# Cross attention over 257 keys: three chunks of 86 against two of 128 with the last key mixed in apart

## The chip, the cores and the metric

One core of a Trainium2 chip runs the whole program. The metric is device time in microseconds for one execution, from the first to the last instruction and the little around them; runs are compared by their medians. TensorE is written PE in the profile, VectorE DVE, ScalarE ACT, GpSimd POOL and SyncE SP.

## What is computed

A transformer of two blocks on x (128 sequences of 32 tokens, 128 features). The change touches one of its six parts, the cross attention of the second block, with a residual around it:

```
x = x + xattn(layernorm(x), ctx)          # ctx: 128 sequences of 257 keys, 128 features
qh = rope(q @ Wq.T), kh = rope(k @ Wk.T)  # 16 heads of 8
scores = qh kh^T / sqrt(8) + attn_mask    # 32 x 257 per head and sequence
scores = where(key_padding_mask, -1e9, scores)
out = softmax(scores) @ (v @ Wv.T)        # then heads joined, @ Wo.T
```

Everything is float32.

## The kernel before

`stage_cross_attention` works through 32 tiles (NT) of 128 tokens. A tile has four sequences (BT = 4); one sequence of a tile is called a **unit** here, u = 4t + j. In a unit the 16 heads form four groups of four (G = 4): a group's scores are 128 rows (4 heads x 32 queries) by 257 keys. The keys are padded to 258 = 3 x 86 (NJ = 3 chunks, JC = 86, JP = 258), since a transpose gives at most 128 rows.

Each engine has its own program, written out by hand, and runs it strictly in its order; counters (semaphores) join them. The loops over tiles are `steps(engine, NT, body)`. In TensorE's body, unit j holds: `scores` of unit u (L2016, eight matmuls of two passes, 32-row shape); `p_transpose` of groups 0 and 1 of the unit before (L2073); `kk`, the keys of the unit after (L2025); `p_transpose` of group 2; `o` of two units before, which spreads the reciprocal sums over rows (L2035) and multiplies values and probabilities (L2040, 32-column shape); `p_transpose` of group 3; `v`, the values of the unit before (L2047). At the end of the second unit of a tile comes the x transpose of the next tile (L2053), of the third its queries (L2058, L2059), of the fourth the output projection of the tile before (L2065). Every float32 matmul stands in the trace as two passes, a transpose as one.

VectorE adds masks and takes the least score (`least`, L2297, one per group), turns the keys by cosine and sine (L2286, L2287), copies the transposed groups 2 and 3 out of PSUM (L2304), takes the reciprocal (L2310), and normalises the output of two units before: `o_keep` (L2315) multiplies the product in PSUM by `nb`, the spread 1/sum that ScalarE has copied out (`n_copy`, L2176). Scores of a unit wait until all four maskings of the unit before are done, since they write the same four banks:

```python
wait(pe, s_masked, G * u)
```

ScalarE takes the exponentials (L2169) and copies transposed groups 0 and 1 (L2183) and the values (L2161). GpSimd makes what the next tile needs, in this order: `keep_mask` (L2218, L2219, L2221), `add_mask` (L2233), `keep_ctx` (L2227, the context without padded keys), `rotate_q` (L2237) and `spread_q` (L2242, the query blocks). The next tile's key product waits for `ck_ready` from `keep_ctx`, and its scores for `q_spread`:

```python
pe.wait_ge(q_spread, t + 1)
```

Three PSUM banks go round as a ring for all results that are not scores or keys (`unit_bank`), and a step that reuses a bank waits for whoever read it last; `o_keep` is one of those readers.

## Time and profile before

| | |
|---|---|
| median of 3 runs | 2471.78 us (2469.35 to 2474.32) |
| the profiled execution | 2464.36 us, its span 2462.7 us |
| busy share of the span | PE 91%, DVE 64%, ACT 54%, POOL 41% |
| cross attention in the span | from about 1133 to 1815 us; full TensorE clock from 1153 us on |

The rows of the trace come in a section below. A timeline row names start, duration, engine, line, operation, output<-inputs and the number of merged instructions; in brackets, how long the engine sat idle before it and what ended that. A matmul's modelled end lies about 0.16 us behind the start of the next, so lengths of steps on TensorE are read from start to start.

### The profile page before, as it was taken

What the parts mean: (1) busy time and instruction counts of PE and PEld (TensorE: products, weight loads), DVE (VectorE), ACT (ScalarE), POOL (GpSimd) and SP (SyncE); (2) the same over time, 40 slices, a digit from 0 to 9 for tenths busy, and PEclk for the clock granted to TensorE, in tenths of its full rate; (3) what the DMA queues carried; (4) which work ended last, traced back from release to release, by engine and by line L of the source; (5) the groups of instructions that cost most, each with busy time, mean ns of one, the idle gap of its engine ahead of it and who ended that gap; (6) DMA issues with size and microseconds to landing.
All of it is one profiled execution on the core that took longest, in us unless ns stands there. A gap on an engine that the chain in (4) does not pass through costs nothing. (4 is left out here: it accounts for less than half of the span.)

```text
span 2462.7 us, 90206 instructions
## 1 busy us (share of the span) xinstructions
PE 2248.3 (91%) x32612; PEld 1707.5 (69%) x32613; DVE 1585.3 (64%) x4583; ACT 1336.3 (54%) x3729; POOL 1020.0 (41%) x924
## 2 busy tenths in 40 slices
PE   5989999987999879997999999999979999979994
PEld 3657777764888757775777777777756656666892
DVE  4567777764877543335777777777756766654442
ACT  3555555556777443333777777777755555542331
POOL 0023333322777400003555555555516666634115
PEclk9999999997999669998999999999989999989997
DMA  5630000000000000000111110111131000000112
GB/s 139 174 123 2 0 0 0 0 1 1 0 0 0 0 1 1 0 0 25 35 33 32 32 32 32 32 32 32 52 127 35 0 0 0 0 1 32 41 43 73
DMA packets 38094, 71.62 MB, mean 29 GB/s; under 512 B 6128, under 2 KB 26480, under 8 KB 37360
## 3 DMA queue, kind: packets, MB, share of 16 engines
q1 hardware_dynamic: 34672, 63.55, 8.5%
q0 software_dynamic: 3328, 6.82, 0.9%
q8 instruction: 59, 0.97, 0.2%
q14 instruction: 35, 0.29, 0.0%
HBM read 60.91 MB, written 9.44 MB: 29 GB/s over the span
## 5 line engine op out<-in xcount | busy, mean ns | idle before, releaser
L2297 DVE CUSTOM_DVE_ANT_0 xat_scores<-bank,xat_mask_b 128x257 f32<-128x257 f32 x512 | 212.5, 423 | 96.8 <-PE bank L2016 90.5
L2169 ACT ACTIVATE xat_scores<-xat_scores,xat_least 128x257 f32<-128x257 f32 x512 | 257.4, 503 | 12.1 <-DVE xat_least L2297 12.1
L2073 PE MATMUL bank<-ident,xat_scores 128*86 128x128 f32 x1536 | 240.4, 280 | 0.0
L2073 PEld LDWEIGHTS bank<-ident,xat_scores 128*86 128x86 f32 x1536 | 157.7, 122 | 83.5 <-ACT xat_scores L2169 40.9
L982 POOL TENSOR_TENSOR gqa_rnorm<-gqa_norm_min,gqa_minus_half 128x12 f32<-128x12 f32 x64 | 145.9, 2279 | 103.7 <-DVE gqa_norm_min L1059 103.7
L2183 ACT ACTIVATE xat_p_T<-bank 86x384 f32<-86x384 f32 x256 | 122.7, 480 | 121.8 <-PE bank L2073 121.8
L629 POOL TENSOR_TENSOR lin_q_softmax<-lin_q_exp,lin_q_rsum 128x512 f32<-128x512 f32 x64 | 66.8, 1043 | 246.0 <-DVE lin_q_rsum L685 246.0
L1599 DVE SCALAR_TENSOR_TENSOR X<-bank,expert_shares,X 128x128 f32 (+1 forms) x256 | 72.0, 343 | 149.0 <-PE bank L1564 149.0
L1585 ACT ACTIVATE moe_gelu<-bank 128x512 f32<-128x512 f32 x128 | 76.5, 597 | 145.7 <-PE bank L1556 145.7
L1323 POOL TENSOR_TENSOR bat_scores<-bat_scores,bat_max 128x512 f32<-128x512 f32 x128 | 131.9, 1041 | 55.8 <-DVE bat_max L1355 54.1
L1564 PEld LDWEIGHTS bank<-moe_w,moe_gelu 128*128 128x128 f32 x1024 | 124.2, 192 | 30.1 <-issue 18.7
L1207 PEld LDWEIGHTS bank<-bat_v_ones,bat_p_T 128*128 128x128 f32 x1024 | 128.6, 197 | 23.7 <-ACT bat_p_T L1273 23.5
L2304 DVE COPY xat_p_T<-bank 86x384 f32<-86x384 f32 x256 | 139.9, 546 | 0.6 <-PE bank L2073 0.6
L1350 DVE TENSOR_TENSOR bat_scores<-bank,bat_causal_add 128x512 f32<-128x512 f32 x128 | 87.7, 686 | 66.7 <-PE bank L1189 60.2
L1207 PE MATMUL bank<-bat_v_ones,bat_p_T 128*128 128x9 f32 x1024 | 129.9, 254 | 0.0
L1556 PE MATMUL bank<-ln_T,moe_w 128*128 (+1 forms) x256 | 122.2, 601 | 5.9 <-PEq L1440 5.9
L1564 PE MATMUL bank<-moe_w,moe_gelu 128*128 128x128 f32 x1024 | 124.5, 275 | 0.0
L2227 POOL TENSOR_TENSOR xat_ctx_kept<-xat_keep,xat_ctx_T 128x1028 f32<-128x1028 f32 x32 | 70.1, 2192 | 110.6 <-DMA xat_ctx_T<-in_ctxT 110.6
L2040 PE MATMUL bank<-xat_p_T,xat_v 86*32 86x128 f32 x3072 | 107.6, 272 | 0.0
L2047 PE MATMUL bank<-xat_w_v,xat_ctx_T 128*86 128x128 f32 x768 | 104.8, 273 | 0.5 <-DVE xat_p_T L2304 0.5
L2252 POOL MEMSET xat_scores<- 128x1 f32 x8 | 0.3, 99 | 249.3 <-POOLq L108 249.3
L2016 PE MATMUL bank<-xat_k_cos,xat_q_blocks 32*128 32x257 f32 x1024 | 92.7, 431 | 8.5 <-DVE xat_least L2297 4.3
(295 smaller groups left out, 5989.0 us busy)
## 6 DMA issues: line engine op xcount, KB each, us to landing
glu_ctx_N<-in_ctxN SPq DMA_DIRECT2D x32, 576.0 KB, 4.4
xat_ctx_T<-in_ctxT SPq DMA_DIRECT2D x32, 516.0 KB, 3.5
xat_pad<-in_xat_pad SPq DMA_DIRECT2D x32, 128.5 KB, 3.3
expert_w<-in_glx_w SPq DMA_DIRECT2D x1, 4096.0 KB, 14.4
slot_rows<-gqa_zero_rows SPq DMA_DIRECT2D x1, 2560.0 KB, 11.4
slt_rows<-slot_rows SPq DMA_DIRECT2D x40, 64.0 KB, 1.8
slot_results<-slt_y POOLq DMA_DIRECT2D x40, 64.0 KB, 1.8
moe_w<-in_moe_w SPq DMA_DIRECT2D x2, 1024.0 KB, 5.9
```

The lines of the kernel that those rows point to most:

```text
L982: pool.tensor_tensor(rn[h][:, :], sm[h][:, :], half_neg[:, :], ALU.pow).then_inc(rnorm, 1)
L1207: m = pe.matmul(pO[:, o:o + V1], pt[g][:, i * P:(i + 1) * P], va[slot][:, g, :], start=True, stop=True)
L1323: pool.tensor_tensor(sx[g][:, :, :], sx[g][:, :, :], spread(mx[g][:, :], P), ALU.subtract).then_inc(s_shifted, 1)
L1556: pe.matmul(pH[e % 2][c][:, :], w1[:, e, c * P:(c + 1) * P], k.LT[:, ts(b, TB), :], start=True, stop=True).then_inc(h_made, 1)
L1564: m = pe.matmul(pY[e % 2][:, i * D:(i + 1) * D], ge[e % 2][:, c, i * P:(i + 1) * P], w2[:, e, c, :], start=(c == 0), stop=(c == NF - 1))
L2040: m = pe.matmul(dst[r, OC], va[j % 2][:, c, r], pt[j % 2][g][:, c * P:(c + 1) * P], start=(c == 0), stop=(c == NJ - 1))
L2047: m = pe.matmul(dst[0:JC, c * P:(c + 1) * P], cT[slot][:, j, c * JC:(c + 1) * JC], wv[:, :], start=True, stop=True)
L2073: m = pe.transpose(dst[0:JC, c * P:(c + 1) * P], sx[j % 2][g][:, c * JC:(c + 1) * JC], k.ident[:, :])
L2169: act.activation(sx[j % 2][g][:, 0:J], sx[j % 2][g][:, 0:J], ACT.Exp, bias=mn[j % 2][g][:, 0:1], scale=-1.0, accum_out=sm[j % 2][:, g:g + ...
L2183: act.activation(pt[j % 2][g][:, :], unit_bank(*at)[0:JC, 0:NJ * P], ACT.Copy).then_inc(pa_copied, 1)
L2297: dve.tensor_tensor_reduce(sx[j % 2][g][:, 0:J], pS[g][:, 0:J], mb[slot][:, j, :], 1.0, BIG, ALU.add, ALU.min, mn[j % 2][g][:, 0:1]).then_ ...
L2304: dve.tensor_copy(pt[j % 2][g][:, :], unit_bank(*at)[0:JC, 0:NJ * P]).then_inc(pd_copied, 1)
```

## The change

The keys are split as 257 = 2 x 128 + 1 (NC = 2). Transposes, value products and output products do two chunks of 128. The last key is treated apart. For its probability, `v` has four more matmuls per unit which spread column 256 of the unnormalised probabilities over the 32 rows of each head group, as the reciprocal sums are spread, into a third block of the values' bank; ScalarE copies the three blocks together. For its values, one small matmul per tile (in `v` of j = 0) makes them for all four sequences as columns of four, and ScalarE copies them to `vl`. On VectorE `o_mix` stands where `o_keep` stood: product in PSUM plus spread probability times the value as a per-row scalar, into `om`. The multiplication by 1/sum, still called `o_keep`, goes to GpSimd. `nb` and `om` have two buffers. Waits on `o_kept` for a free bank become waits on `o_mixed`; the projection still waits for `o_kept`. The eight memsets of the padding column go. Score buffers are now free after the spread (`v_made`) instead of after the transposes. GpSimd's order is written anew, with `read_pad` split off `keep_mask` and `keep_ctx` ahead of `add_mask`.

```diff
+    NC, LAST = 2, J - 1
...
-        va = [sb(f"v{i}", [JC, NJ, P]) for i in range(2)]
-        sx = [[sb(f"scores{i}_{g}", [P, JP]) for g in range(G)] for i in range(2)]
+        va = [sb(f"v{i}", [P, NC + 1, P]) for i in range(2)]
+        vl = [sb(f"v_last{i}", [P, BT]) for i in range(2)]
+        sx = [[sb(f"scores{i}_{g}", [P, J]) for g in range(G)] for i in range(2)]
         mn = [[sb(f"least{i}_{g}", [P, 1]) for g in range(G)] for i in range(2)]
         sm = [sb(f"p_sum{i}", [P, G]) for i in range(2)]
         rs = [sb(f"p_rsum{i}", [P, G]) for i in range(2)]
-        pt = [[sb(f"p_T{i}_{g}", [JC, NJ * P]) for g in range(G)] for i in range(2)]
-        nb = sb("rsum_of_row", [P, QH, S])
+        pt = [[sb(f"p_T{i}_{g}", [P, NC * P]) for g in range(G)] for i in range(2)]
+        nb = [sb(f"rsum_of_row{i}", [P, QH, S]) for i in range(2)]
+        om = [sb(f"o_mixed{i}", [P, QH, S]) for i in range(2)]
...
+        VC, PC, LC = slice(0, NC * P), slice(NC * P, (NC + 1) * P), slice((NC + 1) * P, (NC + 1) * P + BT)
...
-                for c in range(NJ):
+                for c in range(NC):
                     for g in range(G):
                         r = slice(32 * g, 32 * g + 32)
                         m = pe.matmul(dst[r, OC], va[j % 2][:, c, r], pt[j % 2][g][:, c * P:(c + 1) * P],
-                                      start=(c == 0), stop=(c == NJ - 1))
+                                      start=(c == 0), stop=(c == NC - 1))
                 m.then_inc(no_made, 1)
 
             def v(t, slot, j, at):
                 dst = unit_bank(*at)
-                for c in range(NJ):
-                    m = pe.matmul(dst[0:JC, c * P:(c + 1) * P], cT[slot][:, j, c * JC:(c + 1) * JC], wv[:, :],
-                                  start=True, stop=True)
+                if j == 0:
+                    pe.matmul(dst[:, LC], wv[:, :], cT[slot][:, :, LAST], start=True, stop=True)
+                for c in range(NC):
+                    pe.matmul(dst[:, c * P:(c + 1) * P], cT[slot][:, j, c * P:(c + 1) * P], wv[:, :],
+                              start=True, stop=True)
+                for g in range(G):
+                    m = pe.matmul(dst[32 * g:32 * g + 32, PC], sx[j % 2][g][:, LAST:J].broadcast_to([P, 32]),
+                                  k.ident[:, :], start=True, stop=True)
...
-                for c in range(NJ):
-                    m = pe.transpose(dst[0:JC, c * P:(c + 1) * P], sx[j % 2][g][:, c * JC:(c + 1) * JC], k.ident[:, :])
+                for c in range(NC):
+                    m = pe.transpose(dst[:, c * P:(c + 1) * P], sx[j % 2][g][:, c * P:(c + 1) * P], k.ident[:, :])
...
-                    pe.wait_ge(const_set, 2 * G)
...
                         if j == 1:
-                            wait(pe, o_kept, u - 2)
+                            wait(pe, o_mixed, u - 2)
...
                     if j == 3 and not first:
-                        pe.wait_ge(o_kept, u - 1)
+                        pe.wait_ge(o_mixed, u - 1)
                         y(t - 1, 1 - slot, (j, XX))
...
                 wait(act, no_made, u - 1)
-                act.activation(va[j % 2][:, :, :], unit_bank(*at)[0:JC, 0:NJ * P].rearrange("p (c f) -> p c f", f=P),
+                wait(act, o_mixed, u - 1)
+                if j == 0:
+                    act.activation(vl[slot][:, :], unit_bank(*at)[:, LC], ACT.Copy).then_inc(vl_copied, 1)
+                act.activation(va[j % 2][:, :, :], unit_bank(*at)[:, 0:PC.stop].rearrange("p (c f) -> p c f", f=P),
                                ACT.Copy).then_inc(v_copied, 1)
...
                 act.wait_ge(no_made, u + 1)
-                wait(act, o_kept, u)
-                act.activation(nb[:, :, :], unit_bank(*at)[:, RC].rearrange("p (h q) -> p h q", q=S),
+                wait(act, o_kept, u - 1)
+                act.activation(nb[j % 2][:, :, :], unit_bank(*at)[:, RC].rearrange("p (h q) -> p h q", q=S),
                                ACT.Copy).then_inc(n_copied, 1)
 
...
-                act.activation(pt[j % 2][g][:, :], unit_bank(*at)[0:JC, 0:NJ * P], ACT.Copy).then_inc(pa_copied, 1)
+                act.activation(pt[j % 2][g][:, :], unit_bank(*at)[:, 0:NC * P], ACT.Copy).then_inc(pa_copied, 1)
...
+            def o_keep(t, slot, j):
+                u = BT * t + j
+                pool.wait_ge(o_mixed, u + 1)
+                pool.wait_ge(n_copied, u + 1)
+                wait(pool, y_made, t - 1)
+                pool.tensor_tensor(os_[slot][:, :, j, :], om[j % 2][:, :, :], nb[j % 2][:, :, :],
+                                   ALU.mult).then_inc(o_kept, 1)
+
+            def read_pad(t, slot):
                 pool.wait_ge(pad_landed[slot], 16 * (half(t, slot) + 1))
                 pool.sem_inc(pool_waited, 1)
                 pool.tensor_scalar(keep[:, :, :], pad[slot][:, :, :], -1.0, 1.0, ALU.mult, ALU.add).then_inc(kept, 1)
                 pool.tensor_scalar(mp[:, :, :], pad[slot][:, :, :], PADDED, 0.0, ALU.mult, ALU.add).then_inc(padded, 1)
+
+            def keep_mask(t, slot):
...
-                    for i in range(2):
-                        for g in range(G):
-                            pool.memset(sx[i][g][:, J:JP], 0.0).then_inc(const_set, 1)
...
+                if not first:
+                    o_keep(t - 1, 1 - slot, 2)
+                if not last:
+                    read_pad(t + 1, 1 - slot)
+                if not first:
+                    o_keep(t - 1, 1 - slot, 3)
                 if not last:
                     keep_mask(t + 1, 1 - slot)
+                o_keep(t, slot, 0)
+                if not last:
+                    keep_ctx(t + 1, 1 - slot)
                     add_mask(t + 1, 1 - slot)
-                    keep_ctx(t + 1, 1 - slot)
                     rotate_q(t + 1)
+                o_keep(t, slot, 1)
+                if not last:
                     spread_q(t + 1, 1 - slot)
+                if last:
+                    o_keep(t, slot, 2)
+                    o_keep(t, slot, 3)
             steps(pool, NT, body)
...
-                wait(dve, t_made, n - 2 * G + 1)
+                wait(dve, v_made, u - 1)
...
-                dve.tensor_copy(pt[j % 2][g][:, :], unit_bank(*at)[0:JC, 0:NJ * P]).then_inc(pd_copied, 1)
+                dve.tensor_copy(pt[j % 2][g][:, :], unit_bank(*at)[:, 0:NC * P]).then_inc(pd_copied, 1)
...
-            def o_keep(t, slot, j, at):
-                dve.wait_ge(n_copied, BT * t + j + 1)
-                wait(dve, y_made, t - 1)
-                dve.tensor_tensor(os_[slot][:, :, j, :], unit_bank(*at)[:, OC].rearrange("p (h q) -> p h q", q=S),
-                                  nb[:, :, :], ALU.mult).then_inc(o_kept, 1)
+            def o_mix(t, slot, j, at):
+                u = BT * t + j
+                dve.wait_ge(n_copied, u + 1)
+                dve.wait_ge(vl_copied, t + 1)
+                wait(dve, o_kept, u - 1)
+                dve.scalar_tensor_tensor(out=om[j % 2][:, :, :], in0=va[j % 2][:, NC, :].rearrange("p (h q) -> p h q", q=S),
+                                         scalar=vl[slot][:, j:j + 1],
+                                         in1=unit_bank(*at)[:, OC].rearrange("p (h q) -> p h q", q=S),
+                                         op0=ALU.mult, op1=ALU.add).then_inc(o_mixed, 1)
...
                     if more:
-                        o_keep(*two, (j, NO))
+                        o_mix(*two, (j, NO))
```

On TensorE, the first unit of a tile within the loop, from its scores to the spread of 1/sum. Before:

```order
L2016 MATMUL bank<-xat_k_cos,xat_q_blocks 128x257 x4
L2016 MATMUL bank<-xat_k_sin,xat_q_blocks 128x257 x4
L2073 MATMUL bank<-ident,xat_scores_0 86x128 x3
L2073 MATMUL bank<-ident,xat_scores_1 86x128 x3
L2025 MATMUL bank<-xat_ctx_kept,xat_w_k 128x257
L2073 MATMUL bank<-ident,xat_scores_2 86x128 x3
L2035 MATMUL bank<-ident,xat_p_rsum 32x128 x4
```

Now:

```order
L2021 MATMUL bank<-xat_k_cos,xat_q_blocks 128x257 x4
L2021 MATMUL bank<-xat_k_sin,xat_q_blocks 128x257 x4
L2083 MATMUL bank<-ident,xat_scores_0 128x128 x2
L2083 MATMUL bank<-ident,xat_scores_1 128x128 x2
L2030 MATMUL bank<-xat_ctx_kept,xat_w_k 128x257
L2083 MATMUL bank<-ident,xat_scores_2 128x128 x2
L2040 MATMUL bank<-ident,xat_p_rsum 32x128 x4
```

The transposed probabilities come in two blocks of 128 keys for each group instead of three of 86. The same unit from the last matmul of the output product to the scores of the next unit. Before:

```order
L2040 MATMUL bank<-xat_p_T_3,xat_v 32x128
L2073 MATMUL bank<-ident,xat_scores_3 86x128 x3
L2047 MATMUL bank<-xat_w_v,xat_ctx_T 86x128 x3
L2016 MATMUL bank<-xat_k_cos,xat_q_blocks 128x257 x4
L2016 MATMUL bank<-xat_k_sin,xat_q_blocks 128x257 x4
```

Now:

```order
L2045 MATMUL bank<-xat_p_T_3,xat_v 32x128
L2083 MATMUL bank<-ident,xat_scores_3 128x128 x2
L2054 MATMUL bank<-xat_w_v,xat_ctx_T 128x128 x2
L2057 MATMUL bank<-ident,xat_scores_0 32x128
L2057 MATMUL bank<-ident,xat_scores_1 32x128
L2057 MATMUL bank<-ident,xat_scores_2 32x128
L2057 MATMUL bank<-ident,xat_scores_3 32x128
L2021 MATMUL bank<-xat_k_cos,xat_q_blocks 128x257 x4
L2021 MATMUL bank<-xat_k_sin,xat_q_blocks 128x257 x4
```

Four spreads of the last key's probability (`bank<-ident,xat_scores`, 32 rows each) stand between the values and the next scores.

GpSimd, the steps of one tile (its body at L2213). Before:

```order
L2218 TENSOR_SCALAR xat_keep<-xat_pad 128x1028
L2219 TENSOR_SCALAR xat_mask_pad<-xat_pad 128x1028
L2221 TENSOR_TENSOR xat_mask_kept<-xat_keep,xat_mask_negated 128x1028
L2233 TENSOR_TENSOR xat_mask_b<-xat_mask_kept,xat_mask_pad 128x1028
L2227 TENSOR_TENSOR xat_ctx_kept<-xat_keep,xat_ctx_T 128x1028
L2237 TENSOR_TENSOR xat_q_rotated<-xat_q_products 128x256
L2242 TENSOR_TENSOR xat_q_blocks<-xat_q_rotated,xat_head_in_group 128x1024
```

Now:

```order
L2232 TENSOR_TENSOR xat_o<-xat_o_mixed,xat_rsum_of_row 128x4x32
L2238 TENSOR_SCALAR xat_keep<-xat_pad 128x1028
L2239 TENSOR_SCALAR xat_mask_pad<-xat_pad 128x1028
L2232 TENSOR_TENSOR xat_o<-xat_o_mixed,xat_rsum_of_row 128x4x32
L2243 TENSOR_TENSOR xat_mask_kept<-xat_keep,xat_mask_negated 128x1028
L2232 TENSOR_TENSOR xat_o<-xat_o_mixed,xat_rsum_of_row 128x4x32
L2249 TENSOR_TENSOR xat_ctx_kept<-xat_keep,xat_ctx_T 128x1028
L2255 TENSOR_TENSOR xat_mask_b<-xat_mask_kept,xat_mask_pad 128x1028
L2259 TENSOR_TENSOR xat_q_rotated<-xat_q_products 128x256
L2232 TENSOR_TENSOR xat_o<-xat_o_mixed,xat_rsum_of_row 128x4x32
L2264 TENSOR_TENSOR xat_q_blocks<-xat_q_rotated,xat_head_in_group 128x1024
```

Four normalisations (`xat_o`) stand between the steps for the next tile. The third belongs to the first unit of the running tile, the fourth to its second; the first two are of the tile before. The context product and the mask sum have changed places.

## Rows read from the trace of the kernel before

**Rows 1.** Busy times of one tile of the stage; columns: stretch, length, each engine
```profile
1460.62:1481.32 20.70, 20.60 (x285) 16.46 (x285) 16.07 (x61) 14.65 (x50) 11.44 (x7) 1.00 0.10 32
```

**Rows 2.** Timeline of TensorE, same tile: start us, us, engine, line, operation
```profile
1465.55 0.72 PE L2016 MATMUL bank<-xat_k_cos,xat_q_blocks 32*128 32x257 f32 x8
...
1470.75 0.72 PE L2016 MATMUL bank<-xat_k_cos,xat_q_blocks 32*128 32x257 f32 x8
...
1475.41 1.06 PE L2065 MATMUL bank<-xat_w_out_of_head,xat_o 128*128 128x128 f32 x8
1476.40 0.72 PE L2016 MATMUL bank<-xat_k_cos,xat_q_blocks 32*128 32x257 f32 x8
...
1477.48 0.86 PE L2073 MATMUL bank<-ident,xat_scores 128*86 128x128 f32 x6
1478.17 0.60 PE L2025 MATMUL bank<-xat_ctx_kept,xat_w_k 128*128 128x257 f32 x2
1478.61 0.49 PE L2073 MATMUL bank<-ident,xat_scores 128*86 128x128 f32 x3
1479.03 0.42 PE L2035 MATMUL bank<-ident,xat_p_rsum 128*32 128x128 f32 x8
1479.27 0.84 PE L2040 MATMUL bank<-xat_p_T,xat_v 86*32 86x128 f32 x24
1480.04 0.53 PE L2073 MATMUL bank<-ident,xat_scores 128*86 128x128 f32 x3
1480.41 0.82 PE L2047 MATMUL bank<-xat_w_v,xat_ctx_T 128*86 128x128 f32 x6
1481.32 0.72 PE L2016 MATMUL bank<-xat_k_cos,xat_q_blocks 32*128 32x257 f32 x8
```

**Rows 3.** Timeline of VectorE, a tile's first unit (same columns)
```profile
1478.22 0.43 DVE L2297 CUSTOM_DVE_ANT_0 xat_scores<-bank,xat_mask_b 128x257 f32<-128x257 f32 x1
...
1478.81 0.43 DVE L2286 TENSOR_TENSOR xat_k_cos<-bank,xat_cos_k 128x257 f32<-128x257 f32 x1 [0.16 <-PE bank L2025]
...
1479.48 0.54 DVE L2304 COPY xat_p_T<-bank 86x384 f32<-86x384 f32 x1
1479.95 0.41 DVE L2297 CUSTOM_DVE_ANT_0 xat_scores<-bank,xat_mask_b 128x257 f32<-128x257 f32 x1
...
1480.49 0.29 DVE L2315 TENSOR_TENSOR xat_o<-bank,xat_rsum_of_row 128x128 f32<-128x128 f32 x1
1480.84 0.43 DVE L2297 CUSTOM_DVE_ANT_0 xat_scores<-bank,xat_mask_b 128x257 f32<-128x257 f32 x1
```

**Rows 4.** Timeline of ScalarE, same unit: the copy of 1/sum
```profile
1480.18 0.28 ACT L2176 ACTIVATE xat_rsum_of_row<-bank 128x128 f32<-128x128 f32 x1 [0.29 <-PE bank L2040]
```

**Rows 5.** Timeline of GpSimd, same tile (same columns)
```profile
1464.04 2.19 POOL L2227 TENSOR_TENSOR xat_ctx_kept<-xat_keep,xat_ctx_T 128x1028 f32<-128x1028 f32 x1 [3.54 <-DMA xat_ctx_T<-in_ctxT]
1471.63 0.73 POOL L2237 TENSOR_TENSOR xat_q_rotated<-xat_q_products 128x256 f32<-128x256 f32 x1 [5.40 <-DVE xat_q_products L2279]
1472.43 1.89 POOL L2242 TENSOR_TENSOR xat_q_blocks<-xat_q_rotated,xat_head_in_group 128x1024 f32<-128x1024 f32 x1
...
1478.90 2.38 POOL L2233 TENSOR_TENSOR xat_mask_b<-xat_mask_kept,xat_mask_pad 128x1028 f32<-128x1028 f32 x1 [0.16 <-POOL xat_mask_kept L2221]
```

**Rows 6.** Groups by line, whole kernel: count | busy us, mean ns of one | idle before
```profile
L1599 DVE SCALAR_TENSOR_TENSOR X<-bank,expert_shares,X 128x128 f32 (+1 forms) x256 | 72.0, 343 | 149.0 <-PE bank L1564 149.0
...
L352 DVE COPY glu_ctx_T<-bank 128x258 f32<-128x258 f32 x64 | 24.9, 418 | 9.1 <-PE bank L253 8.8
...
L622 POOL TENSOR_TENSOR X<-X,lin_b_out 128x128 f32 x28 | 13.4, 478 | 0.0
```

**Rows 7.** Busy times of two other stretches; the timeline of TensorE in the second
```profile
1137.00:1147.00 10.00, 4.38 (x20) 2.30 (x20) 8.33 (x9) 0.41 (x1) 8.30 (x6) 0.50 0.21 81
2228.50:2250.00 21.50, 19.15 (x86) 11.51 (x85) 13.74 (x38) 4.18 (x7) 7.94 (x8) 1.00 0.06 22
...
2240.35 1.16 PE L1711 MATMUL bank<-shared_w,glx_gh 128*128 128x128 f32 x8 [2.15 <-DVE glx_gh L1832]
```

More of the change, by code:

```diff
@@ L1959, in stage_cross_attention @@
         RC, OC = slice(0, P), slice(P, 2 * P)
-        next_loaded, const_set, wo_ready = sem("next_weights_loaded"), sem("constants_set"), sem("w_out_masked")
+        VC, PC, LC = slice(0, NC * P), slice(NC * P, (NC + 1) * P), slice((NC + 1) * P, (NC + 1) * P + BT)
+        next_loaded, wo_ready = sem("next_weights_loaded"), sem("w_out_masked")
         landed = [sem("ctx_landed0"), sem("ctx_landed1")]
@@ L1972, in stage_cross_attention @@
         recip, no_made, n_copied, o_kept = sem("recip_done"), sem("o_made"), sem("rsum_copied"), sem("o_kept")
+        o_mixed, vl_copied = sem("o_mixed"), sem("last_v_copied")
         y_made, added = sem("y_made"), sem("residual_chain")
@@ L2122, in body @@
                     if j == 1 and not last:
-                        wait(pe, o_kept, u - 1)
+                        wait(pe, o_mixed, u - 1)
                         x_transpose(t + 1, 1 - slot, (j, XX))
                     if j == 2 and not last:
-                        wait(pe, o_kept, u - 1)
+                        wait(pe, o_mixed, u - 1)
                         q(t + 1, 1 - slot, (j, XX))
                     if j == 3 and not first:
-                        pe.wait_ge(o_kept, u - 1)
+                        pe.wait_ge(o_mixed, u - 1)
                         y(t - 1, 1 - slot, (j, XX))
@@ L2144, in body @@
                     v(t, slot, 3, (0, VV))
-                    pe.wait_ge(o_kept, u - 1)
+                    pe.wait_ge(o_mixed, u - 1)
                     o(t, slot, 3, (0, XX))
@@ L2214, in _ @@
         def _(pool):
-            def keep_mask(t, slot):
+            def o_keep(t, slot, j):
[6 more added lines that the diff above has]
+            def read_pad(t, slot):
                 pool.wait_ge(pad_landed[slot], 16 * (half(t, slot) + 1))
@@ L2364, in body @@
                     t_copy(t, slot, 3, 2, (0, T2))
-                    o_keep(t, slot, 2, (0, NO))
+                    o_mix(t, slot, 2, (0, NO))
                     t_copy(t, slot, 3, 3, (0, T3))
                     reciprocal(t, slot, 3)
-                    o_keep(t, slot, 3, (0, XX))
+                    o_mix(t, slot, 3, (0, XX))
                     add(t, (1, T1))
```

## The prediction

> **What bounds the kernel now.** I read the cross-attention stage alone (the change touches nothing else), and in it one tile out of the loop: first the busy times, then TensorE's timeline, then the engines that it waits for. Over the 20.70 us of that tile TensorE is busy for 20.60, VectorE 16.07, ScalarE 14.65, GpSimd 11.44 [rows 1]. So TensorE's own instructions set the period of a tile; the others follow it. The timeline shows how a unit (one sequence of the tile) is made [rows 2]: with S for the start of its scores, the units start at 1460.62 (second of the tile; the stretch of [rows 1] begins with it), 1465.55 (third), 1470.75 (fourth), 1476.40 (first of the next tile) and 1481.32, so they last 4.93, 5.20, 5.65 and 4.92 us. A unit's common part is 1.08 scores, 0.69 six transposes, 0.44 keys, 0.42 three transposes, 0.24 spread of 1/sum, 0.77 output product, 0.37 three transposes and (the unit that ends in the output projection: up to the row at 1475.41 all goes the same) 0.65 values: 4.66. What is left, 0.27, 0.54 and 0.99, is the x transpose, the queries and the output projection. Only the first unit has slack: 4.66 and a switch of 0.09 (below) make 4.75, and it took 4.92, since its successor's scores waited for the last masked scores of VectorE, 0.48 after their start at 1480.84 [rows 3]. That wait is next in line once TensorE is faster.
>
> **What a pass costs.** Six transposes take 0.69 and three 0.37, so one more costs 0.11 with 86-column weights [rows 2]. With 128-column weights eight passes of the projection take 0.99 up to the next scores, 0.11 each without the switch. The width of the weights costs nothing; the number of passes counts. Three transposes ahead of the 32-column matmuls take 0.42 instead of 0.33: 0.09 for the change of tile shape, and 0.04 more before the second transpose after one (0.37 for three).
>
> **TensorE, per unit.** Removed: 4 of 12 transposes, 0.44; a third of the output product (8 of 24 passes that run four at a time: two rounds of 0.11), 0.22; 2 of 6 value passes, 0.21. Added: eight passes that spread key 257's probability, like the 0.24 of the spread of 1/sum, and a switch of shape ahead of them, 0.09. Common part: 4.66 - 0.87 + 0.33 = 4.12. Where a 128-wide step follows (x transpose, queries, projection), switching back costs 0.13. Once per tile, in the second unit, two 128-wide passes for the last keys' values, 0.23. TensorE's own need is then 4.21, 4.12+0.13+0.27+0.23=4.75, 4.79 and 5.24, together 18.99 instead of 20.53.
> The Trainium skill, TensorEngine Tiling (Array Packing), section Key Properties, says that changing the tiling mode drains the array. It speaks against the spread, which adds a change per unit; the 0.09 of [rows 2] agrees, and without it the four needs would be about 0.2 less each and the result below about 0.2 us per tile less.
>
> **VectorE's loop, first unit.** From S, before: second masking at 1.82, cos keys at 2.41 (waits for the key product), copy of the third transposed block at 3.08, third masking at 3.55, output at 4.09, fourth masking at 4.44, next scores at 4.92 [rows 3]. After: the keys come 0.22 earlier, so the cos product follows the second masking (1.82 and its 0.43) at 2.22; copy at 2.89; a copy of 256 columns instead of 384 is 0.13 shorter (0.55 us now, and 418 ns for 258 columns elsewhere [rows 3, 6]): third masking at 3.23. The output waits for ScalarE's copy of 1/sum, which ended at 1480.46 [rows 4], or 4.06 after S, and depends on the output product, now 0.55 earlier (0.22 + 0.11 + 0.22): 3.52. So o_mix starts at 3.64, right behind the masking. It is a three-operand form; I price it by the 343 ns of the expert accumulation against 0.29 before [rows 3, 6]: done at 3.98. Fourth masking at 4.04, next scores at 4.52. That is above TensorE's 4.21, so the first unit lasts 4.52; the others stay TensorE's. ScalarE's copies shrink too; it has 6 us of 20.7 idle and stays hidden. The nine waits that now name o_mixed find it at the place on VectorE where o_kept was, so nothing there gets later.
> If that were all, a tile would last 4.52+4.75+4.79+5.24 = 19.30 instead of 20.70.
>
> **GpSimd's new place in the loop.** Before, GpSimd ran nearly a tile ahead: the context product started when its transfer landed (1464.04), and the queries, the last thing that the next tile's scores need, waited for VectorE only (1471.63) and were ready at 1474.32, 2.1 us ahead of the scores at 1476.40 [rows 2, 5]. Its idle times ahead of those two, 3.54 and 5.40 us, show how far it was ahead. Now its queue holds o_keep(t, 0) ahead of the context product of tile t+1. That step waits for o_mix(t, 0), which VectorE issues two units later, in unit 3. Behind it stand, in order, the context product, the mask sum, the rotation, o_keep(t, 1) and the spread of the queries. From S of unit 3 (I write u3): o_mix done 3.98, hand-over 0.08 (GpSimd's spacing between dependent steps, 1471.63+0.73 to 1472.43), o_keep 0.47 (128x128 on GpSimd, 478 ns [rows 6]), context product 2.19, mask sum 2.38, rotation 0.75, o_keep 0.47 (its o_mix is done at 4.79+3.98 = 8.77 or a little later, earlier than GpSimd gets there), spread 1.89 [rows 5], and 0.07 between each, 0.08 to TensorE: 3.98+0.08+0.47+2.19+2.38+0.75+0.47+1.89+0.35+0.08 = 12.64. TensorE wants the context product at u3+4.79+1.55 = 6.34 and gets it at 6.8: it waits 0.5 in unit 4. It then wants the queries at 4.79+0.5+5.24 = 10.53 and gets them at 12.64: it waits 2.1. **A tile lasts 4.52 + 4.75 + 12.64 = 21.91 us, 1.21 more than before.** TensorE's saving is not lost, it is turned into a wait.
>
> **Sum.** 31 tiles wait for queries from the loop: 31 x 1.21 = 37.5. The last has no successor and gains 1.4; the end of the stage pays 0.6 for two GpSimd steps between o_mix and the projection. The eight memsets and their wait go, at nothing: TensorE's start waits far longer for other loads. Net +37 us. The profiled execution took 2464.4 (span 2462.7), so its successor would take 2501; the median of the three runs is 2471.8, 7.4 above the profiled one, and against it I expect **2508 us**.
>
> **Bounds.** Two things have no row before. The three-operand mix with a per-row scalar: from 0.29 (the plain product) to 0.43 (masking, the longest form with PSUM), 0.1 either way in the chain. GpSimd's product that writes 4x32 pieces: from 0.36 to 0.73 (half and all of the 256-element rotation [rows 5]), and it stands twice in the chain: -0.2 to +0.5. The switch between shapes in the new place: 0 to 0.2, twice ahead of u3: -0.2 to +0.2. That gives 21.4 to 22.7 for a tile, or 2492 to 2532.
>
> **Rivals.**
> *GpSimd does not bind; faster.* If its chain were over by u3+10.0, the tile would last 19.3 and the time would be 2471.8 - 32 x 1.4 + 0.6 = 2428. For it speaks the busy share, 11.44 of 20.70, with 1.9 more to come: there is room in sum. Against it: the work stands behind a late wait. It decides at 12.64 - 10.0 = 2.6 us less chain; break-even is 1.2 us less. No row is off by so much, yet a mistake of mine about when o_mix(t, 0) is issued (a unit earlier would give it) would do it. Chance 0.10, and 0.03 that it comes out within 5 us of no change.
> *The clock falls in the new waits.* With TensorE idle 2 us in each tile it may be granted 1.2 GHz instead of 2.4 for a stretch. At the stage's start, with waits of 2.5 and 3.9 us, the clock was at half; yet in the shared expert stage it stayed at full through a wait of 2.15 us among dense work [rows 7]. Were a unit per tile at half speed, its 4.1 us of TensorE would double: 31 x 4 = 124, about 2630. Chance 0.05. [...]
> *VectorE and GpSimd slow one another.* The Trainium skill, Perfetto Trace Analysis, section Optimizing Scalar/DVE Operations, warns that they share an SBUF read port, so that moving work between them might not help. In this stage the GpSimd products already ran beside a VectorE busy for 16.07 of 20.70 us, so that is in the durations used. Chance 0.04 that 1 us per tile more comes of it: 2540.
>
> **How the numbers follow.** Forecast and its bounds 0.78, the port 0.04, the clock 0.05, even 0.03, faster 0.10. What this kernel's measurement can tell from no change is 0.2%, 5 us. Slower by more: 0.78+0.04+0.05 = 0.87. The range 2480 to 2540 holds the forecast with its bounds, a chain 0.4 us shorter still, and the port; outside are the clock, faster and even, 0.18.
>
> **What would show it.** Right: scores of a tile's first unit start about 21.9 us apart; among the longest waits a new one of TensorE on GpSimd's query blocks, about 2 us, 31 times, and a short one on the context product; GpSimd's waits on the transfer are gone, and it waits for o_mix instead; the unit's common part is near 4.1; units 1 to 3 of a tile last 4.5 to 4.8. Wrong: no such wait and a period of 19.3; or the same wait but a clock below 1.00 in the stage; or o_mix(t, 0) earlier than unit 3. If the common part is 4.5 or more, passes with wider weights cost more than I took.

## The result and the profile after

The changed kernel took 2489.32 us (median of 4 runs, 2488.18 to 2492.93), the kernel before 2470.57 us on the same chips: ratio 1.0081, interval 1.0066 to 1.0095. The change made the program slower by 19 us. The profiled execution spans 2488.5 us. The prediction said 2508, in a range from 2480 to 2540: the direction and the cause came out, the size was half of what was forecast. One run of e1 below (2751.6 us), one of e2 (4735.0 us) and one of the kernel before beside e5 to e8 (3806.3 us) fell in a slower state and are left out of medians and ratios.

The busy times of one tile, from the scores of its first unit to those of the next tile's first (stretch, length, then busy us and instructions of TensorE's matmuls, its weight loads, VectorE, ScalarE and GpSimd, then the granted clock as a share of full speed, the DMA share and GB/s):

```profile
1469.28:1490.76 21.48, 20.02 (x264) 14.58 (x264) 15.42 (x60) 14.23 (x50) 13.05 (x11) 1.00 0.09 31
```

Against [rows 1], TensorE is busy 20.02 of 21.48 us instead of 20.60 of 20.70, so 1.46 us are idle where 0.10 were, and they sit in one place. Its timeline (a tile's third, fourth and next first and second unit, read by the rows of the cosine scores):

```profile
1478.63 0.71 PE L2021 MATMUL bank<-xat_k_cos,xat_q_blocks 32*128 32x257 f32 x8
...
1482.02 0.68 PE L2054 MATMUL bank<-xat_w_v,xat_ctx_T 128*128 128x128 f32 x4
1482.62 0.42 PE L2057 MATMUL bank<-ident,xat_scores 128*32 128x128 f32 x8
1482.98 0.49 PE L2068 MATMUL bank<-xat_xT,xat_w_q 128*128 128x128 f32 x2
...
1483.62 0.72 PE L2021 MATMUL bank<-xat_k_cos,xat_q_blocks 32*128 32x257 f32 x8
...
1485.35 0.70 PE L2030 MATMUL bank<-xat_ctx_kept,xat_w_k 128*128 128x257 f32 x2
...
1487.87 0.43 PE L2057 MATMUL bank<-ident,xat_scores 128*32 128x128 f32 x8
1488.23 1.16 PE L2075 MATMUL bank<-xat_w_out_of_head,xat_o 128*128 128x128 f32 x8
1490.76 0.72 PE L2021 MATMUL bank<-xat_k_cos,xat_q_blocks 32*128 32x257 f32 x8 [1.37 <-POOL xat_q_blocks L2264]
...
1495.10 0.72 PE L2021 MATMUL bank<-xat_k_cos,xat_q_blocks 32*128 32x257 f32 x8
...
1499.94 0.72 PE L2021 MATMUL bank<-xat_k_cos,xat_q_blocks 32*128 32x257 f32 x8
```

The units that [rows 2] showed at 4.93, 5.20, 5.65 and 4.92 us now last 4.84 (second, 1495.10 to 1499.94), 4.99 (third), 7.14 (fourth) and 4.34 (first). Up to the output projection (4.61 us after its start) the fourth is no longer than forecast; then, at about 1489.4, TensorE has nothing left and starts the next scores only at 1490.76, 1.37 us of it put down to GpSimd's query blocks. GpSimd's timeline of the same tile says why:

```profile
1482.62 0.46 POOL L2232 TENSOR_TENSOR xat_o<-xat_o_mixed,xat_rsum_of_row 128x128 f32<-128x128 f32 x1 [2.18 <-DVE xat_o_mixed L2349]
1483.04 2.19 POOL L2249 TENSOR_TENSOR xat_ctx_kept<-xat_keep,xat_ctx_T 128x1028 f32<-128x1028 f32 x1
1485.18 2.38 POOL L2255 TENSOR_TENSOR xat_mask_b<-xat_mask_kept,xat_mask_pad 128x1028 f32<-128x1028 f32 x1
1487.51 0.74 POOL L2259 TENSOR_TENSOR xat_q_rotated<-xat_q_products 128x256 f32<-128x256 f32 x1
1488.20 0.47 POOL L2232 TENSOR_TENSOR xat_o<-xat_o_mixed,xat_rsum_of_row 128x128 f32<-128x128 f32 x1
1488.61 1.90 POOL L2264 TENSOR_TENSOR xat_q_blocks<-xat_q_rotated,xat_head_in_group 128x1024 f32<-128x1024 f32 x1
```

In [rows 5] the context product started when its transfer had landed, at 1464.04, and the query blocks were done 2.1 us early. Now the context product stands behind the normalisation at 1482.62, which starts 3.99 us into unit 3, right behind VectorE's mix:

```profile
1481.84 0.42 DVE L2329 CUSTOM_DVE_ANT_0 xat_scores<-bank,xat_mask_b 128x257 f32<-128x257 f32 x1
...
1482.19 0.35 DVE L2349 SCALAR_TENSOR_TENSOR xat_o_mixed<-xat_v,xat_v_last,bank 128x128 f32<-128x128 f32 x1
1482.48 0.43 DVE L2329 CUSTOM_DVE_ANT_0 xat_scores<-bank,xat_mask_b 128x257 f32<-128x257 f32 x1
```

From there GpSimd works without a gap until 1490.51, and TensorE's scores follow at 1490.76. The view of the waits, 1150 to 1820 us (who waited <- for whom: us in total, times, longest):

```profile
POOL xat_o L2232 <- DVE xat_o_mixed L2349: 261.3, 93, 9.9
...
PEld bank L2021 <- issue: 48.6, 35, 2.6
...
PE bank L2021 <- POOL xat_q_blocks L2264: 39.5, 29, 2.4
...
PEld bank L2030 <- issue: 6.3, 28, 0.2
...
PE bank L2021 <- issue: 2.5, 2, 1.3
```

TensorE waits ahead of the first scores in all 31 tiles: 29 times the view names the query blocks (1.3 to 1.4 us, 2.4 in the first tile), twice it names nothing ("issue", 1.3 and 1.2 us). The row of the weight loads (PEld) shows the same waits a second time, since the loads for these scores wait too. GpSimd's own longest wait went from the transfer and the query products to the mix. The groups that answer to the priced steps (busy us, and mean ns of one behind the comma):

```profile
L2336 DVE COPY xat_p_T<-bank 128x256 f32<-128x256 f32 x256 | 107.0, 418 | 0.2 <-PE bank L2083 0.2
...
L2232 POOL TENSOR_TENSOR xat_o<-xat_o_mixed,xat_rsum_of_row 128x128 f32<-128x128 f32 x128 | 58.6, 458 | 274.8 <-DVE xat_o_mixed L2349 274.8
...
L2349 DVE SCALAR_TENSOR_TENSOR xat_o_mixed<-xat_v,xat_v_last,bank 128x128 f32<-128x128 f32 x128 | 44.5, 348 | 4.6 <-ACT xat_rsum_of_row L2188 3.3
```

Over the 30 periods between first units, read off the starts of the cosine scores, the mean was 20.74 us before and is 21.33 now: 30 x 0.59 = 17.7 us. The first tile, which begins at a granted clock of 1.2 GHz, is 1.8 us longer; the last, which waits for nobody, is 1.2 shorter up to its last scores. Together that is 18.3 us of the 19. The two profiled executions differ by 25.8 us; the other 7.5 lie ahead of these tiles and behind them, where the kernels are the same.

### The profile page after: what moved, and what is told of

The parts are those of the page before. It is cut to its first block and busy times, and to the rows that moved or that the text cites. A ratio compares the mean times of both kernels' runs of the same rounds, so it can differ in the third digit from the quotient of the medians.

```text
span 2488.5 us, 88806 instructions
## 1 busy us (share of the span) xinstructions
PE 2232.9 (90%) x31908; PEld 1648.5 (66%) x31909; DVE 1560.3 (63%) x4583; ACT 1319.7 (53%) x3761; POOL 1070.9 (43%) x1044
## 5 line engine op out<-in xcount | busy, mean ns | idle before, releaser
L2329 DVE CUSTOM_DVE_ANT_0 xat_scores<-bank,xat_mask_b 128x257 f32<-128x257 f32 x512 | 207.1, 424 | 129.9 <-PE bank L2021 129.2
L2083 PE MATMUL bank<-ident,xat_scores 128*128 128x128 f32 x1024 | 189.1, 287 | 0.0
L2195 ACT ACTIVATE xat_p_T<-bank 128x256 f32<-128x256 f32 x256 | 96.4, 377 | 158.8 <-PE bank L2083 158.8
L2232 POOL TENSOR_TENSOR xat_o<-xat_o_mixed,xat_rsum_of_row 128x128 f32<-128x128 f32 x128 | 58.6, 458 | 274.8 <-DVE xat_o_mixed L2349 274.8
L2083 PEld LDWEIGHTS bank<-ident,xat_scores 128*128 128x128 f32 x1024 | 115.9, 141 | 81.1 <-issue 48.1
L2336 DVE COPY xat_p_T<-bank 128x256 f32<-128x256 f32 x256 | 107.0, 418 | 0.2 <-PE bank L2083 0.2
L2181 ACT ACTIVATION_READ_ACCUMULATOR xat_scores<-xat_scores,xat_least 128x1 f32 x512 | 97.6, 191 | 0.0
L1273 ACT ACTIVATE bat_p_T<-bank 128x512 f32<-128x512 f32 x128 | 76.4, 597 | 31.7 <-PE bank L1197 30.4
```

The source lines that it names most:

```text
L2083: m = pe.transpose(dst[:, c * P:(c + 1) * P], sx[j % 2][g][:, c * P:(c + 1) * P], k.ident[:, :])
L2181: act.activation(sx[j % 2][g][:, 0:J], sx[j % 2][g][:, 0:J], ACT.Exp, bias=mn[j % 2][g][:, 0:1], scale=-1.0, accum_out=sm[j % 2][:, g:g + ...
L2195: act.activation(pt[j % 2][g][:, :], unit_bank(*at)[:, 0:NC * P], ACT.Copy).then_inc(pa_copied, 1)
L2329: dve.tensor_tensor_reduce(sx[j % 2][g][:, 0:J], pS[g][:, 0:J], mb[slot][:, j, :], 1.0, BIG, ALU.add, ALU.min, mn[j % 2][g][:, 0:1]).then_ ...
L2336: dve.tensor_copy(pt[j % 2][g][:, :], unit_bank(*at)[:, 0:NC * P]).then_inc(pd_copied, 1)
```

## The experiments

The theory (A): the cost is where GpSimd's waits stand in its queue. The rivals: (B) the work that GpSimd took over, by its length or by contention with VectorE; (C) TensorE's wider steps and the spread eat their own saving. "Period" is the mean over 30 tiles, from the same rows as above, and the units are given from the first to the fourth of a tile. The edits are shown shortened. Those of e1 to e3 start from the changed kernel, that of e4 from the kernel before, those of e5 to e7 from e1, e8 from e7 and e9 from e8.

### e1: the same steps, in an order that waits late

```diff
-                if not first: o_keep(t - 1, .., 3)
-                if not last:  keep_mask
-                o_keep(t, slot, 0)
-                if not last:  keep_ctx, add_mask, rotate_q
-                o_keep(t, slot, 1)
-                if not last:  spread_q
+                if not last:  keep_mask
+                if not first: o_keep(t - 1, .., 3)
+                if not last:  keep_ctx, add_mask
+                o_keep(t, slot, 0)
+                if not last:  rotate_q, spread_q
+                o_keep(t, slot, 1)
```

> The changed kernel with the same work on GpSimd in another order: the two normalisations of the running tile stand behind the context product and mask sum, and behind the query spread. Theory A (the place of the waits in GpSimd's queue sets the period): the wait of TensorE on the query blocks goes; the units keep 4.43, 4.83, 4.99 us and the fourth takes 5.60, so 19.85 us per tile instead of 21.34; 31 x 1.49 = 46 us less, about 2443 us, faster than both kernels. Theory B (GpSimd slows down, or slows VectorE, by the work that it took over): same work, so the time stays near 2489 us. Theory C (wider transposes and the spread cost TensorE what they save): near 2470 us, the fourth unit at 5.6 but the others longer than before.

Measured: 2436.89 us, ratio to the kernel before 0.9859 (0.9805 to 0.9914). Units 4.45, 4.84, 4.99, 5.44, period 19.71 (forecast 19.85). TensorE's timeline, a tile's fourth and next first unit:

```profile
1457.82 0.71 PE L2021 MATMUL bank<-xat_k_cos,xat_q_blocks 32*128 32x257 f32 x8
...
1462.17 1.16 PE L2075 MATMUL bank<-xat_w_out_of_head,xat_o 128*128 128x128 f32 x8
1463.26 0.72 PE L2021 MATMUL bank<-xat_k_cos,xat_q_blocks 32*128 32x257 f32 x8
...
1467.61 0.72 PE L2021 MATMUL bank<-xat_k_cos,xat_q_blocks 32*128 32x257 f32 x8
```

The projection and the scores behind it now follow without a wait (1462.17, 1463.26). GpSimd, same tile:

```profile
1457.47 0.45 POOL L2232 TENSOR_TENSOR xat_o<-xat_o_mixed,xat_rsum_of_row 128x128 f32<-128x128 f32 x1
1458.70 0.73 POOL L2259 TENSOR_TENSOR xat_q_rotated<-xat_q_products 128x256 f32<-128x256 f32 x1 [0.78 <-DVE xat_q_products L2313]
1459.50 1.90 POOL L2264 TENSOR_TENSOR xat_q_blocks<-xat_q_rotated,xat_head_in_group 128x1024 f32<-128x1024 f32 x1
```

The query blocks are done at 1461.40, 1.9 us before they are needed. Nothing but the order differs from the changed kernel: B is out, and C too, since TensorE's timeline marks no idle time in the second to fourth units and the tile is 1.0 us shorter than before the change. (The first unit, 4.45, is held by VectorE's fourth masking; TensorE alone would need 4.35.)

### e2 and e3: one of the two waits moved

e2 moves `keep_ctx` ahead of the first normalisation, `o_keep(t, slot, 0)`:

```diff
-                o_keep(t, slot, 0)
-                if not last:  keep_ctx, add_mask, rotate_q
+                if not last:  keep_ctx
+                o_keep(t, slot, 0)
+                if not last:  add_mask, rotate_q
```

> Only the context product moves, ahead of the first normalisation of the running tile. Theory A: the long chain is 2.1 us shorter, but now the second normalisation ahead of the query spread binds: its mix is done 3.99 us into unit 4 (4.99 after unit 3), then 0.42, 1.90 and 0.25: 11.55 from the start of unit 3 instead of 12.08. Period 20.81 us, 16 us less than the changed kernel: 2473 us. Theory B: 2489 us.

e3 moves the other:

```diff
-                o_keep(t, slot, 1)
                 if not last:  spread_q
+                o_keep(t, slot, 1)
```

> Only the second normalisation moves, behind the query spread. Theory A: the chain from the first normalisation stays and is one step of 0.42 us shorter, period 20.92 us, 13 us less: 2476 us. Theory B: 2489 us.

Measured: e2 2476.25 us (ratio 1.0012, 0.9986 to 1.0038), period 20.80 (forecast 20.81); e3 2472.94 us (ratio 1.0011, 0.9991 to 1.0032), period 21.09 (forecast 20.92). Neither can be told from the kernel before; both periods lie below the changed kernel's 21.33, and above e1's. In e2 the second normalisation binds, as forecast; GpSimd's timeline:

```profile
1470.89 0.73 POOL L2259 TENSOR_TENSOR xat_q_rotated<-xat_q_products 128x256 f32<-128x256 f32 x1
1473.14 0.46 POOL L2232 TENSOR_TENSOR xat_o<-xat_o_mixed,xat_rsum_of_row 128x128 f32<-128x128 f32 x1 [1.51 <-DVE xat_o_mixed L2351]
1473.56 1.89 POOL L2264 TENSOR_TENSOR xat_q_blocks<-xat_q_rotated,xat_head_in_group 128x1024 f32<-128x1024 f32 x1
```

It idles 1.51 us with the query blocks next in its queue, until the mix of a later unit lets it pass. So each of the two waits alone is enough to hold TensorE; only both moved free it. e3's size was off by 0.17 us, and its timeline says by what:

```profile
1474.68 2.39 POOL L2255 TENSOR_TENSOR xat_mask_b<-xat_mask_kept,xat_mask_pad 128x1028 f32<-128x1028 f32 x1
1477.02 0.74 POOL L2259 TENSOR_TENSOR xat_q_rotated<-xat_q_products 128x256 f32<-128x256 f32 x1
1477.84 1.89 POOL L2264 TENSOR_TENSOR xat_q_blocks<-xat_q_rotated,xat_head_in_group 128x1024 f32<-128x1024 f32 x1
```

The query blocks now start 0.82 us after the rotation whose result they read, where in the changed kernel the normalisation between them started 0.69 after the rotation and the blocks 0.41 behind it. Taking a step of 0.41 out gained 0.28: the step had filled the time from the end of the rotation to the start of the step that reads its result.

### e4: the waits without the work, in the kernel before

```diff
                     keep_mask(t + 1, 1 - slot)
-                    add_mask(t + 1, 1 - slot)
+                    pool.wait_ge(o_kept, BT * t + 1)
                     keep_ctx(t + 1, 1 - slot)
+                    add_mask(t + 1, 1 - slot)
                     rotate_q(t + 1)
+                    pool.wait_ge(o_kept, BT * t + 2)
                     spread_q(t + 1, 1 - slot)
```

> The kernel before with the waits alone: GpSimd normalises nothing, but waits for the first unit's output (VectorE's) ahead of context product and mask sum, which stand in the new order, and for the second's ahead of the query spread. Theory A: output done 4.38 us into unit 3, then 2.14, 2.33, 0.70; the second output is done at 5.20+4.38 = 9.58, then 1.90 and 0.25: scores at 11.8 from unit 3 instead of 10.85; a tile lasts 21.65 us instead of 20.74, 28 us more than the kernel before: 2498 us. Theory B (the work does it): same as the kernel before, 2470 us.

Measured: 2503.93 us, ratio 1.0145 (1.0089 to 1.02), period 21.85 (forecast 21.65); 31 x 1.11 = 34 us. Timelines of TensorE and of GpSimd, around the start of a third unit (1461.64) and the next tile's first (1473.47):

```profile
1461.64 0.71 PE L2016 MATMUL bank<-xat_k_cos,xat_q_blocks 32*128 32x257 f32 x8
...
1466.85 0.72 PE L2016 MATMUL bank<-xat_k_cos,xat_q_blocks 32*128 32x257 f32 x8
...
1473.47 0.83 PE L2016 MATMUL bank<-xat_k_cos,xat_q_blocks 32*128 32x257 f32 x7 [0.90 <-POOL xat_q_blocks L2242]
```

```profile
1466.10 2.18 POOL L2227 TENSOR_TENSOR xat_ctx_kept<-xat_keep,xat_ctx_T 128x1028 f32<-128x1028 f32 x1 [10.11 <-DVE xat_o L2317]
1468.24 2.38 POOL L2233 TENSOR_TENSOR xat_mask_b<-xat_mask_kept,xat_mask_pad 128x1028 f32<-128x1028 f32 x1
1470.58 0.72 POOL L2237 TENSOR_TENSOR xat_q_rotated<-xat_q_products 128x256 f32<-128x256 f32 x1
1471.44 1.89 POOL L2242 TENSOR_TENSOR xat_q_blocks<-xat_q_rotated,xat_head_in_group 128x1024 f32<-128x1024 f32 x1
```

GpSimd idles 10.11 us ahead of the context product, although its input had been on its way since 1456.80 and landed 3.4 us later, and TensorE pays at 1473.47. Two wait instructions and no arithmetic cost more here than the whole change cost, since TensorE's steps had not been shortened: that shows the wait as sufficient by itself. The edit also puts the context product ahead of the mask sum; both stand between the two waits, so the length of the chain does not depend on their order, but the order alone was not run.

### e5: the multiplication back on VectorE

```diff
+                    if more:                 # VectorE, behind reciprocal(*one)
+                        o_keep(*two)
...
-                o_keep(...)                  # GpSimd, all six
```

> As e1, but the multiplication by 1/sum goes back to VectorE, as its own step behind the reciprocal; GpSimd is left with the steps for the next tile, and its waits on the mixing are gone. Theory A (the wait was the cost, and the hand-over itself bought nothing, since TensorE sets the units and VectorE is idle behind the reciprocal): period 19.7 us as in e1, 2440 us. Rival (VectorE is full): its loop grows by 0.3 us per unit, period 20.9 us, 2477 us.

Measured: 2433.46 us, ratio 0.9852 (0.9822 to 0.9883), period 19.71, the same as e1's 19.71. GpSimd's waits are those of [rows 5] again (waits, 1155 to 1760 us):

```profile
POOL xat_ctx_kept L2241 <- DMA xat_ctx_T<-in_ctxT: 164.5, 29, 6.0
...
POOL xat_q_rotated L2251 <- DVE xat_q_products L2296: 78.0, 31, 7.5
```

Giving the multiplication to GpSimd bought nothing once it stood late in the queue: VectorE had room for it behind the reciprocal.

### e6: without the spread

```diff
-                for g in range(G):
-                    m = pe.matmul(dst[32 * g:32 * g + 32, PC], sx[j % 2][g][:, LAST:J]...
```

> As e1, without the four matmuls per unit that spread the last key's probability; ScalarE copies two blocks of the values' bank, and the mix takes its first operand from the first of them. Left out: key 257's probability in the output. It prices the spread with its changes of tile shape. From e1's timeline TensorE's need falls from 4.35, 4.83, 4.99, 5.44 to 3.91, 4.26, 4.42, 4.87. If TensorE alone sets the units: period 17.5 us, 2372 us. If VectorE's loop (fourth masking of a unit ahead of the next scores) holds them at about 4.4: 4.4, 4.4, 4.45, 4.87, period 18.1 us, 2391 us. I expect the second.

This version leaves out key 257's probability, so it computes something else; it serves as a price alone.

Measured: 2395.01 us, ratio 0.9708 (0.968 to 0.9736). Units 4.43, 4.38, 4.61, 5.05, period 18.47 (forecast 18.1). Its waits name the next holder (same view):

```profile
PEld bank L2021 <- DVE xat_least L2328: 20.3, 56, 0.6
...
PE bank L2021 <- DVE xat_least L2328: 11.5, 33, 0.4
```

The first unit did not move from 4.43 although TensorE's need fell: there VectorE's fourth masking sets the length, as the prediction said of this unit. The other three fell by 0.39 to 0.45, where I had put 0.57. The 56 waits on the masking are about two a tile: the second unit is held by it too now. The spread, with the part that it adds to ScalarE's copy, is thus worth 1.24 us of a tile, more than the 1.03 (20.74 - 19.71) by which e1 is faster than the kernel before.

### e7, e8, e9: the spread in the tile shape of its neighbour

e7 issues the spread of the unit before just ahead of the spread of 1/sum, where TensorE already is in the 32-column shape, and copies it out in a step of its own:

```diff
                     if some:
                         pe.wait_ge(pa_copied, 2 * u - 1)
+                        spread_p(*one, (j, NO))
                     if more:
                         o(*two, (j, NO))
...
+                        p_copy(*one, (j, NO))      # ScalarE
                         n_copy(*two, (j, NO))
```

> As e1, with the spread moved from behind the values to just ahead of the spread of 1/sum, in the same tile shape, and copied out by ScalarE in a step of its own ahead of the copy of 1/sum. On TensorE only 0.24 us per unit are left of it: needs 4.15, 4.50, 4.66, 5.11, together 18.4. But the copy of 1/sum ends 0.5 us later, the mix starts about 3.9 us into a unit and the fourth masking behind it at 4.3: VectorE's loop holds the units at about 4.8: period 19.4 us, 2430 us. If VectorE's loop did not matter: 18.4 us, 2400 us.

Measured: 2459.35 us, ratio 0.9966 (0.9948 to 0.9983); units 4.93, 4.83, 5.04, 5.49, period 20.28, 0.57 longer than e1 instead of 0.3 shorter. VectorE's timeline:

```profile
1465.06 0.41 DVE L2353 CUSTOM_DVE_ANT_0 xat_scores<-bank,xat_mask_b 128x257 f32<-128x257 f32 x1
...
1465.84 0.35 DVE L2374 SCALAR_TENSOR_TENSOR xat_o_mixed<-xat_last_p,xat_v_last,bank 128x128 f32<-128x128 f32 x1 [0.36 <-ACT xat_rsum_of_row L2198]
1466.17 0.43 DVE L2353 CUSTOM_DVE_ANT_0 xat_scores<-bank,xat_mask_b 128x257 f32<-128x257 f32 x1
```

The mix waits 0.36 us for the copy of 1/sum, and the fourth masking stands behind it, which holds the first unit at 4.93. The direction of that was expected, not that it would cost more than the shape change gave back. The third and fourth units do not end with the masking: they keep their 5.04 and 5.49 in e8.

e8 puts the mix behind the fourth masking:

```diff
-                    if more:
-                        o_mix(*two, (j, NO))
                     least(t, slot, j, 3)
+                    if more:
+                        o_mix(*two, (j, NO))
```

> As e7, with VectorE's mix behind the fourth masking, so that the next scores no longer wait for it. If e7 is held by that loop, this falls to TensorE's needs: period 18.4 us, 2400 us, the fastest of all. If not, it stays where e7 is.

Measured: 2429.81 us, ratio 0.9843 (0.9814 to 0.9872); units 4.16, 4.79, 5.04, 5.49, period 19.48. The first unit is as forecast (4.15); the others miss by 0.3 to 0.4, because the queries, the x transpose and the projection reuse the bank that the mix reads. TensorE's timeline:

```profile
1469.46 0.61 PE L2063 MATMUL bank<-xat_w_v,xat_ctx_T 128*128 128x128 f32 x4
1470.25 0.49 PE L2074 MATMUL bank<-xat_xT,xat_w_q 128*128 128x128 f32 x2 [0.18 <-DVE xat_o_mixed L2374]
```

The four passes of the values, 0.44 us, are through at 1469.9; the queries start at 1470.25, after the mix of 1469.85 to 1470.20 on VectorE.

e9 makes the two copies out of that bank one:

```diff
-                        p_copy(*one, (j, NO))
-                    if more:
-                        n_copy(*two, (j, NO))
+                        n_copy(t, slot, j, (j, NO), more, True)   # one copy of 256 columns
```

> As e8, with ScalarE's two copies out of the output's bank (last probability, 1/sum) made one of 256 columns. e8's timeline shows its period of 19.48 us held by x transpose, queries and projection, which wait for the mix to leave their bank (queries issued 0.35 us after TensorE was free). One copy ends 0.17 us earlier than two, and the mix with it: those three units shorten by 0.17 each, period 18.97 us, 16 us less than e8: 2414 us. If that wait were not what holds them, the period stays at 19.48 and the time at 2430 us.

Measured: 2418.37 us, ratio 0.9808 (0.978 to 0.9836); units 4.16, 4.68, 4.94, 5.39, period 19.17. It is the fastest version that computes everything, 1.9% under the kernel before. Each of the three units shortened by 0.10, not 0.17. The timelines of ScalarE say why: in e8 the two copies start 3.52 and 3.69 us into a unit and the second ends at 3.97; in e9 the single one starts at 3.47 and takes 0.38, not 0.28, so that it ends at 3.85. The mix comes 0.10 earlier (3.90 instead of 4.00), and the weight loads of queries and projection still wait for it, about 0.27 us each.

## Why the prediction was right or wrong

**The mechanism** held: a unit's work on TensorE got shorter and GpSimd's chain from o_mix(t, 0) to the query blocks became the bound. The wait, its place, its coming back in all 31 tiles and the normalisation's start (3.99 into unit 3 against 4.06) are in the trace; e1 removes it by order alone, e4 makes it by waits alone, e2 and e3 show both waits at work.

**TensorE's share** held to 0.1 us where it counted: second unit 4.83 against 4.75, first 4.43 against 4.52. The third, 4.99 against 4.79, and the fourth, 5.44 in e1 against 5.24, lie inside the chain and cost nothing. But TensorE's own needs were priced too low: 4.35, 4.83, 4.99 and 5.44 in e1, 19.61 together instead of 18.99. From the values to the spread it takes 0.60 (1482.02 to 1482.62), where four passes and the change of shape make 0.53, and from the projection to the scores 1.09 in e1 against the 0.99 of [rows 2]. Had GpSimd not bound, the tile would have taken 19.71 and not 19.30. The width of the weights costs nothing: the transposes of 128 columns go by 0.11 a piece like those of 86.

**The term that was mis-sized** is the sum of the chain, "0.07 between each". The rows of GpSimd after the change start 0.42, 2.14, 2.33, 0.69 and 0.41 apart, 5.99 together, where I had 0.47+2.19+2.38+0.75+0.47 and five gaps, 6.61. I had taken the gap from the one pair in [rows 5] where a step reads the result of the step just before it. The steps of this chain do not, and start 0.04 to 0.06 before the reported end of the one ahead instead. The last hand-over to TensorE was longer (from the start of the blocks to the scores 2.08 on average, against 1.97; 2.15 in the tile shown). From the start of unit 3 to the next scores it makes 12.07 on average instead of 12.64 us, and with -0.09 and +0.08 from the first two units 21.33 instead of 21.91. Against 20.74 for the kernel before, where I had read 20.70 off a single tile (its neighbour takes 20.79), the loss is 0.59 a tile, not 1.21. As the loss is the small difference of two long sums, half a microsecond in one halved it. The lower bound that I gave for the chain, 21.4, rested on the operations whose price I did not know; they came out as priced (mix 348 ns against 343, normalisation 458 against 478). The gap, which I did not vary, moved it instead. So the measured 2489 lies below the 2492 of the bounds and was held by the range's margin for a shorter chain, not by the prices.

**The context product.** I had TensorE wait 0.5 us for it in unit 4. The context product, started at 1483.04 and 2.19 long, was done at 1485.23, and the keys started at 1485.35, 1.73 us into unit 4 instead of the 1.57 without a wait (e1). The view of the waits books it almost wholly as "issue" of the keys' weight loads (6.3 us in 28 waits). Up to the projection unit 4 takes 4.60 on average against 4.35 in e1, so it loses 0.25 there, half of what I had. The product came 0.1 earlier by the shorter chain, and TensorE wanted it 0.2 later, since unit 3 lasted 4.99 and not 4.79. It did not matter, since the longer wait comes later.

**The rivals.** The granted clock stayed at 1.00 over 1155 to 1760 us, though TensorE idles 1.2 us or more in every tile. Contention: the mean of GpSimd's normalisation in the stage, 458 ns, is no longer than the 478 ns of the like step in [rows 6], and e1 does the same work without a loss. "GpSimd does not bind" did not happen, but e1 is that case: 2437 us where I had worked out 2428.

## What to carry to other kernels

An engine that runs ahead is safe only as long as nothing in its queue waits for late work: before a step is given to it, find when the step's input is ready, and what stands behind it. Put such a step behind everything that the critical engine will want from that queue. And price a chain by the start-to-start spacing of steps of the same kind and dependence, not by durations plus one gap.

## What was unexpected about the hardware

- On GpSimd a product or sum of two tensors whose inputs are ready starts 0.04 us before the reported end of the step ahead (o_keep 0.46 long, next start 0.42 later), and 0.08 after it when it reads that step's result (rotation 0.74, blocks 0.82 later, in e3). The dependence is not the only thing that counts: the second reading of the padding mask (L2239, TENSOR_SCALAR) reads nothing of the first (L2238) and yet starts 0.08 us after its end, in every tile of the changed kernel (timeline rows below). No run here tells why. The Trainium skill, Perfetto Trace Analysis, section GPSIMD Engine Instruction, advises timing GpSimd by start-to-start spacing because its reported spans are unreliable; the trace agrees, by 0.12 us per step between the two kinds.
- Moving eight passes into the shape of their neighbours gave no shorter tile by itself (e7: 0.57 us longer); the gain against e1 only showed after the order on VectorE (e8, 0.23 us of a tile) and the copies on ScalarE (e9, 0.54) had been changed as well. What the new order on VectorE would bring without the moved passes was not run.

```profile
1474.06 1.05 POOL L2238 TENSOR_SCALAR xat_keep<-xat_pad 128x1028 f32<-128x1028 uint8 x1
1475.18 1.05 POOL L2239 TENSOR_SCALAR xat_mask_pad<-xat_pad 128x1028 f32<-128x1028 uint8 x1
```
